# A graph kernel of six gather-and-sum stages: sums handed over by groups, a reordered prologue, codes fetched earlier

### What is the reference?

```python
# layer 0: attention with two projections      (stage e0)
messages = h_fwd[src] * direction[:, 0:1] + h_rev[src] * direction[:, 1:2]
scores = leaky_relu(einsum('ef,hf->eh', messages, attn_forward[0]), 0.2)
exp_scores = exp(scores - scores.max(axis=0, keepdims=True))
norm = exp_scores / (segment_sum(exp_scores, dst, N)[dst] + 1e-10)
outs = [segment_sum(messages * norm[:, hd:hd + 1], dst, N) for hd in range(H)]
# layer 1: top 32 of each row, mean over dst    (stage e1)
neigh = segment_sum(_maxk(feat @ W_neigh, 32)[src], dst, n) / maximum(deg, 1.0)[:, None]
# layer 2: 16 relations, forward and backward   (stages e2f, e2b)
m_forward  = typed_pass(feat, Wf, forward_bias, src, dst, etypes, norm_f, n)    # sums by dst
m_backward = typed_pass(feat, Wb, backward_bias, dst, src, etypes, norm_b, n)   # sums by src
# layer 3: two attentions over rows = src       (stages e3a, e3b)
att = exp(clip(einsum('ehd,ehd->eh', q, k), -10.0, 10.0))
agg = segment_sum((att / (segment_sum(att, rows, n)[rows] + 1e-08))[..., None] * v, rows, n)
```

### What was edited?

Sums go over by groups (halves of a group in e2b, e3a and e3b), two groups of products have room in PSUM (two tiles share a bank), one-hots are built two groups ahead, and waits of DVE on its own semaphores become drains. e0 sums a column of ones too, which gives e1 its degrees; e1 gathers 256 columns and no column of ones. In the prologue the bins are counted in an unrolled loop with two masks, PE makes first the product that the tile starts need, POOL no longer clears the accumulator, and DVE does so later. The placed codes are read before the queue waits for `pf_done` and loads the backward weights.

```diff
-        def sum_tile(pe, s, n, h, k, bank, banks, width, rhs):
-            after(pe, of(s, "tile_added"), tiles0[s] + n * G + k - banks + 1)
-            nc.tensor.matmul(ps[:, bank + k, 0:width], onehot[:, h, k, :], rhs,
-                             start=True, stop=True).then_inc(sem(of(s, "tile_sum")), 1)
+        def sum_group(pe, s, n, h, width, rhs):
+            sums, adds = G // SUMS[s], G // ADDS[s]
+            for k in range(G):
+                if k % adds == 0:
+                    if s == "e2b":
+                        after(pe, "group_added", adds0[s] + max(2 * n + k // 2 - 2, 0))
+                    else:
+                        after(pe, of(s, "group_added"), adds0[s] + max(n - 1, 0))
+                last = nc.tensor.matmul(sum_of(s, n, k, width), onehot[:, h, k, :], rhs(k), start=True, stop=True)
+                if k % sums == sums - 1:
+                    last.then_inc(sem(of(s, "group_sum")), 1)
...
         def sum_dve(dve, s, slots, words, block, width, loop=groups):
+            for n in range(AHEAD):
+                next_one_hot(dve, s, slots, words, n)
             def body(n, h):
-                later = not isinstance(n, int) or n > 0
-                if later:
-                    add = adder(dve, s, block, n - 1, 0, width)
-                    add(0)
-                after(dve, "tile_sum", tiles0[s] + G * (n - R + 1))
-                one_hot(dve, s, slots, words, n, h)
-                if later:
-                    for k in range(1, G):
-                        add(k)
+                next_one_hot(dve, s, slots, words, n + AHEAD)
+                add_group(dve, s, block, n, width)
             loop(dve, body)
...
         def count_bin(dve, b):
-            kbf, mask, scan, rank = scratch_gd
-            nc.vector.tensor_scalar(mask, kbf, iota[:, bass.ds(b, 1)], 0.0, ALU.is_equal, ALU.add,
-                                    accum_out=cnt[:, bass.ds(b, 1)]).then_inc(sem("gd_count"), 1)
-            dve.wait_ge(sem("gd_count"), b + 1)
+            kbf, *_ = scratch_gd
+            mask = scratch_gd[1 + b % 2]
+            after(dve, "gd_count", b - 1)
+            nc.vector.tensor_scalar(mask, kbf, iota[:, b:b + 1], 0.0, ALU.is_equal, ALU.add,
+                                    accum_out=cnt[:, b:b + 1]).then_inc(sem("gd_count"), 1)
...
-            with dve.Fori(0, BINS) as b:
+            for b in range(BINS):
                 count_bin(dve, b)
...
+                codes_placed(sp)
+                tiles = codes.rearrange("r w -> (r w)")[0:T * P].rearrange("(t p) -> t p", p=P)
+                full_t = T // P * P
+                weight(codes_t[:, 0:T // P, :], tiles[0:full_t, :].rearrange("(k t) p -> t k p", t=P), "codes_loaded")
+                weight(codes_t[0:T - full_t, T // P, :], tiles[full_t:T, :], "codes_loaded")
                 sp.wait_ge(sem("pf_done"), 1)
                 weight(bias[:, 1, :], bias_b.rearrange("(a n) -> a n", a=1).partition_broadcast(P), "pb_loaded")
                 rk_b = rel_b.rearrange("r (k p) c -> k p r c", p=P)
                 for q in range(PAIRS):
-                    if q == 12 // 2:
-                        codes_placed(sp)
...
                     for k in range(2):
                         weight(rel_res[2 * q + k].rearrange("p (r c) -> p r c", r=2), rk_b[k, :, 2 * q:2 * q + 2, :], "pb_loaded")
...
             pool.sem_inc(sem("gd_scattered"), 1)
-            pool.wait_ge(sem("gd_done"), 1)
-            pool.memset(acc[:, :], 0.0).then_inc(sem("acc_clear"), 1)
             pool.wait_ge(sem("attr_ranged"), 1)
             pool.wait_ge(sem("table_stored"), TABLE_STORED["d0"])
...
-            dve.wait_ge(sem("acc_clear"), 1)
+            link(nc.vector.memset(acc[:, :], 0.0))
+            dve.wait_ge(sem("table_stored"), TABLE_STORED["d0"])
+            link(nc.vector.memset(msgA[:, :, :, W0:W0D], 1.0))
```

More of the change, by code:

```diff
@@ L137, in gnn_program @@
         here_sum = ps[:, 4, 0:P]
-        here = {"e1": here_sum, "e2f": iota[:, :], "e2b": here_sum, "e3a": iota[:, :], "e3b": iota[:, :]}
+        here_back = ps[:, 6, 0:P]
+        here = {"e1": here_sum, "e2f": iota[:, :], "e2b": here_back, "e3a": iota[:, :], "e3b": iota[:, :]}
         x3 = x_sb[:, :].rearrange("p (b c) -> p b c", c=C)
@@ L230, in gnn_program @@
         groups0 = {s: NG * n for s, n in turn.items()}
-        tiles0 = {s: T * n for s, n in turn.items()}
+        SUMS, ADDS = dict.fromkeys(turn, 1) | dict.fromkeys(["e2b", "e3a", "e3b"], 2), dict.fromkeys(turn, 1) | {"e2b": 2}
+        sums0 = {s: sum(NG * SUMS[x] for x in STAGES[:n]) for s, n in turn.items()}
+        adds0 = {s: sum(NG * ADDS[x] for x in STAGES[:n]) for s, n in turn.items()}
+        onehots0 = {s: NG * (n - 1) for s, n in turn.items() if n > 0}
         def of(s, name):
@@ L254, in rows_summed @@
         def rows_summed(pool, s):
-            return lambda n, h: after(pool, "tile_sum", tiles0[s] + G * (n - R + 1) if n >= R else 0)
+            return lambda n, h: after(pool, "group_sum", summed(s, n - R) if n >= R else 0)
         def rows_scored(pool, s):
@@ L278, in tile_blocks, with summed, sum_of @@
             return numbers
-        def adder(dve, s, block, n, bank, width, whole=False):
+        def summed(s, n):
+            return sums0[s] + SUMS[s] * (n + 1)
+        def sum_of(s, n, k, width):
+            if s in ("e0", AGAIN):
+                return ps[:, G * (n % 2) + k, 0:width]
+            if s == "e2b":
+                return ps[:, (2 * n + k // 2) % 3 * 2 + k % 2, 0:width]
+            first_bank = 4 if s in ATTENTIONS else 0
+            at = k % 2 * 256
+            return ps[:, first_bank + n % 2 * 2 + k // 2, at:at + width]
@@ L282, in adder @@
+        def adder(dve, s, block, n, width, before=None):
             of_tile = tile_blocks(block, n, mybir.EngineType.DVE)
+            sums, adds = G // SUMS[s], G // ADDS[s]
             def add(k):
                 b = of_tile[k]
[L286 to L290, removed]
@@ L291, in adder @@
-            return add
-        def add_tiles(dve, s, block, n, bank, width):
-            add = adder(dve, s, block, n, bank, width)
+                if k % sums == 0:
+                    after(dve, of(s, "group_sum"), sums0[s] + SUMS[s] * n + k // sums + 1)
+                if before is None:
+                    dve.drain()
+                else:
+                    before(k)
+                added = nc.vector.tensor_tensor(acc[:, bass.ds(b * width, width)], acc[:, bass.ds(b * width, width)],
+                                                sum_of(s, n, k, width), ALU.add)
@@ L295, in add_tiles, with add_group @@
+                if k % adds == adds - 1:
+                    added.then_inc(sem(of(s, "group_added")), 1)
+                return added
+            return add
+        def add_group(dve, s, block, n, width):
+            add = adder(dve, s, block, n, width)
             for k in range(G):
                 add(k)
-        def sum_tile(pe, s, n, h, k, bank, banks, width, rhs):
-            after(pe, of(s, "tile_added"), tiles0[s] + n * G + k - banks + 1)
-            nc.tensor.matmul(ps[:, bank + k, 0:width], onehot[:, h, k, :], rhs,
-                             start=True, stop=True).then_inc(sem(of(s, "tile_sum")), 1)
+        def sum_group(pe, s, n, h, width, rhs):
+            sums, adds = G // SUMS[s], G // ADDS[s]
+            for k in range(G):
+                if k % adds == 0:
+                    if s == "e2b":
+                        after(pe, "group_added", adds0[s] + max(2 * n + k // 2 - 2, 0))
+                    else:
+                        after(pe, of(s, "group_added"), adds0[s] + max(n - 1, 0))
+                last = nc.tensor.matmul(sum_of(s, n, k, width), onehot[:, h, k, :], rhs(k), start=True, stop=True)
+                if k % sums == sums - 1:
+                    last.then_inc(sem(of(s, "group_sum")), 1)
@@ L305, in sum_pe @@
         def sum_pe(pe, s, width, loop=groups):
             def body(n, h):
-                after(pe, "tile_onehot", groups0[s] + n + 1)
+                after(pe, "tile_onehot", onehots0[s] + n + 1)
                 after(pe, f"rows_ready{h}", gathered(s, n, h))
-                for k in range(G):
-                    sum_tile(pe, s, n, h, k, 0, G, width, rows[:, h * G + k, 0:width])
+                sum_group(pe, s, n, h, width, lambda k: rows[:, h * G + k, 0:width])
             loop(pe, body)
+        AHEAD = 2
@@ L313, in sum_dve, with next_one_hot @@
+        def next_one_hot(dve, s, slots, words, n):
+            if n < NG:
+                after(dve, "group_sum", summed(s, n - R) if n >= R else 0)
+                one_hot(dve, s, slots, words, n, n % R)
         def sum_dve(dve, s, slots, words, block, width, loop=groups):
+            for n in range(AHEAD):
+                next_one_hot(dve, s, slots, words, n)
             def body(n, h):
-                later = not isinstance(n, int) or n > 0
-                if later:
-                    add = adder(dve, s, block, n - 1, 0, width)
```

(121 more changed lines are left out.)

53 lines of the change are left out of this document (24 added, 29 removed).

### Where does the old version spend its time?

How to read it: one execution, slowest core, us unless ns; L and a number is a source line. 1 busy time by engine, 2 the same in 40 slices (tenths; PEclk the granted TensorE clock), 3 DMA queues, 4 the chain that set the end, 5 groups by cost and what they waited for, 6 DMA issues and landing times.

```text
span 7299.9 us, 80105 instructions
## 1 busy us (share of the span) xinstructions
PE 4693.0 (64%) x17709; PEld 3332.8 (46%) x17709; DVE 4473.6 (61%) x11317; ACT 1213.8 (17%) x4097; POOL 5192.8 (71%) x5325
## 2 busy tenths in 40 slices
PE   4555555555555796777776655556666666766666
PEld 3343333233333343444444434335666565656665
DVE  6777666877775433555555444445666666666665
ACT  4655555000000100000000000002111112111113
POOL 4777775377777776777776777775777774777774
PEclk7767666777777898999998877777888887888887
DMA  3332222233333465555554333333333333333333
GB/s 99 59 57 54 51 51 41 77 105 105 105 102 97 102 166 137 158 158 157 159 157 117 105 105 105 105 105 85 104 104 104 103 104 84 104 104 104 104 104 78
DMA packets 499431, 753.21 MB, mean 103 GB/s; under 512 B 217890, under 2 KB 351256, under 8 KB 498712
## 3 DMA queue, kind: packets, MB, share of 16 engines
q0 software_dynamic: 236352, 604.00, 30.1%
q1 hardware_dynamic: 262616, 144.15, 7.2%
HBM read 622.95 MB, written 124.79 MB: 102 GB/s over the span
## 4 chain that ended last, share of the span: by engine, by line
PE 34%; issue 26%; POOL 15%; DMA 9%; DVE 7%; SPq 6%; ACT 3%; DVEq 1%; POOLq 0%; ACTq 0%
PE ps L301 23%; POOL rows L249 15%; PE ps L2069 5%; SPq L1502 4%; PE ps L996 4%; DMA rows<-table,slots_d 3%; DMA rows<-table3b,slots_s 3%; DMA rows<-table3a,slots_s 2%; DVE acc L289 2%; DVE msg L1442 1%; ACT msg L687 1%; ACT big L675 1%; SPq L1498 1%; DMA table2f<-big 1%; DVEq L289 0%
## 5 line engine op out<-in xcount | busy, mean ns | idle before, releaser
L289 DVE TENSOR_TENSOR acc<-acc,ps 128x257 f32 (+3 forms) x4992 | 1875.2, 376 | 1324.5 <-PE ps L301 1139.4
L301 PE MATMUL ps<-rows,onehot 128*128 128x257 f32 (+1 forms) x4992 | 1594.8, 475 | 1215.4 <-issue 1070.6
L249 POOL DMA_INDIRECT rows<-table,slots_d x1664 | 1668.5, 1003 | 645.2 <-issue 474.5
L301 PEld LDWEIGHTS ps<-rows,onehot 128*128 128x128 f32 x4992 | 1114.6, 235 | 1778.9 <-issue 1501.7
L301 PE MATMUL ps<-msg,onehot 128*128 128x136 f32 (+1 forms) x4992 | 1321.6, 427 | 549.2 <-ACT msg L687 442.8
L301 PEld LDWEIGHTS ps<-msg,onehot 128*128 128x128 f32 x4992 | 1007.9, 259 | 852.9 <-issue 604.5
L249 POOL DMA_INDIRECT rows<-table3a,slots_s x832 | 808.5, 972 | 269.8 <-issue 194.9
L249 POOL DMA_INDIRECT rows<-table3b,slots_s x832 | 806.1, 969 | 270.3 <-issue 196.8
L249 POOL DMA_INDIRECT rows<-table2b,slots_s x832 | 796.1, 957 | 271.6 <-issue 221.7
L249 POOL DMA_INDIRECT rows<-table2f,slots_d x832 | 788.0, 947 | 273.7 <-issue 196.5
L1421 DVE TENSOR_TENSOR big<-ps,rows 128x512 f32<-128x512 f32 x416 | 287.8, 692 | 735.6 <-DMA rows<-table3a,slots_s 367.1
(11 more groups left out here) (308 smaller groups left out, 4563.8 us busy)
## 6 DMA issues: line engine op xcount, KB each, us to landing
table2f<-big SPq DMA_DIRECT2D x80, 640.0 KB, 4.8
table2b<-msg SPq DMA_DIRECT2D x200, 256.0 KB, 2.3
rows<-table,slots_d POOLq DMA_INDIRECT x1664
slots_d<-recs_d SPq DMA_DIRECT2D x832, 2.5 KB
rows<-table2f,slots_d POOLq DMA_INDIRECT x832
rows<-table2b,slots_s POOLq DMA_INDIRECT x832
rows<-table3a,slots_s POOLq DMA_INDIRECT x832
rows<-table3b,slots_s POOLq DMA_INDIRECT x832
```

The source lines that it names most:

```text
L249: nc.gpsimd.indirect_dma_start(out=rows[:, j, 0:width], out_offset=None, in_=table[:, :], in_offset=bass.IndirectOffsetOnAxis(ap=slots[:, ...
L289: nc.vector.tensor_tensor(acc[:, bass.ds(b * width, width)], acc[:, bass.ds(b * width, width)], ps[:, bank + k, 0:width], ALU.add).then_in ...
L301: nc.tensor.matmul(ps[:, bank + k, 0:width], onehot[:, h, k, :], rhs, start=True, stop=True).then_inc(sem(of(s, "tile_sum")), 1)
```

### How fast was the old version?

| | before |
|---|---|
| median of 3 runs | 7304.52 us |
| the profiled execution | 7301.62 us, span 7299.9 us |
| POOL busy | 5192.8 us (71%) |
| PE busy | 4693.0 us (64%) |
| DVE busy | 4473.6 us (61%) |
| ACT busy | 1213.8 us (17%) |
| granted clock of PE, mean of the span | 0.812 of full speed |
| chain of waits: PE, issue, POOL, DMA, DVE | 34%, 26%, 15%, 9%, 7% |

### Did it help?

Faster: a run takes 0.97% less time than it did.

The kernel after takes 7228.64 us (median of six runs, 7227.27 to 7239.45) against 7303.15 us before in the same comparison (7293.79 to 7307.97): a ratio of 0.9903, with a 95% interval from 0.989 to 0.9915. It is 74.5 us faster.

The account below looks back on a forecast made before the run. The prediction took POOL's gathers to set the pace, about 1040 us a stage, with gains only between stages: 18 us (codes) + 14 (prologue) + 9 (tails) = 41 us, giving 7264 us, range 7245 to 7288 us.

Parts of the forecast that it names:

- the first one: Gather stages: a gather takes 0.95 us plus 0.3 us of issue, so 832 fill about 1040 us whatever PE and DVE do.
- The prologue: Before the first gather: unrolled counting, needed product first, skipped copies and no POOL memset bring that gather about 14 us earlier.
- The codes: Start of e2f: codes read ahead of twelve weight loads arrive as POOL's ring fills, saving 18 us of its 20.56 us standstill.
- The tails: Ends of e2b and e2f: some 5 us with two groups in PSUM, and about 4 us, 9 us together.
- The way to the other side: e2f: low granted clock, PE 0.5 us a group behind POOL, about 100 us lost, some 7365 us; slower by over 0.2%: 0.05.
- the hand-over by groups: Inside gather stages: lies off POOL's path and can pay only between stages, where POOL stands still.

Follow-up runs that it names:

- e2b: Not a run: the kernel's fourth gather stage, 1048.3 us from first to last gather before the change, 1048.0 us after.
- e3a: Not a run: a gather stage of the kernel, 1060.7 us from first to last gather before the change, 1061.0 us after.
- e3b: Not a run: the kernel's last gather stage, 1058.3 us from first to last gather before the change, 1060.6 us after.
- e0: Not a run: the kernel's first gather stage, 1123.1 us from first to last gather before the change, 1073.8 us after.
- e1: Not a run: the kernel's second gather stage, 1060.7 us from first to last gather before the change, 1057.7 us after.
- e2f: Not a run: the kernel's third gather stage, sharing PE with the backward table; 1060.5 us from first to last gather before the change, 1056.4 us after.

### Why was the prediction wrong?

The prediction was 7264 us in a range from 7245 to 7288 us; the kernel took 7228.64 us, 74.5 us less than before where 41 us had been forecast. The direction was right, the size was not.

**The step that failed was the first one: that a gather takes 0.95 us plus 0.3 us of issue in every stage, whatever DVE does.** It was read from two rows at the end of the fourth stage. The first stage, e0, needed 1123.1 us for its 832 gathers, 1.35 us each, and not the 1040 us that the argument gave it. Its own first and last gather said so, and the median of its gathers, 0.947 us, hid it: most were short, and a third of them lasted up to 1.46 us. A gather that starts while DVE runs an operation with both operands in SBUF does not get on until that operation ends. Before the change 123 gathers of e0 started inside one 0.69 us multiplication and lost 52.6 us; after it, 12 did and lost 2.6 us. e0 fell to 1073.8 us. These 49.3 us are the main cause of the measured outcome and more than the whole miss.

**What in the change did it are the drains of DVE in e0**, which stand where DVE waited on its own semaphores and which the prediction had at nothing. They are dearer: DVE sits idle for 0.17 us ahead of each of 820 additions. That moves the multiplication. Before, it started when ACT had finished its part, a fixed time after rows had landed, and 120 times of 206 just ahead of the next gather; after, DVE comes to it later and does not wait (12.3 us of waiting for ACT instead of 327.4 us). The kernel before with these drains alone took 7258.1 us against 7300.91 us, with e0 at 1081.1 us; the kernel after with the drains of e0 turned back into waits on semaphores took 7290.37 us against 7294.69 us of before, with e0 at 1128.8 us. Whether a gather is hit is a matter of phase: DVE was held back, and POOL lost less. Nothing in the change was made for this, so that the phase fell well was luck; which of the drains in e0 shifts it was not tested.

**The prologue was right.** Forecast were 14 us, since PE can count only once it has finished the first table. PE's counting product came at 53.11 us instead of 62.22 us, right behind that table, and the first gather came 15.3 us earlier, at 75.06 us instead of 90.37 us.

**The codes were sized wrong.** Forecast were 18 us from an earlier read. POOL's standstill shrank from 20.56 to 8.49 us, and from 20.97 us when the read was put back late. The forecast left out that the last placed codes take 8.53 us to land before they can be read: counted from the first gather of e2f, the read began 9.7 us earlier and its data were there 12 us earlier, not 18 us. And the one-hots of e2f, whose operands both lie in SBUF, now met some gathers, which took 8.0 us back. The stage became 4.1 us shorter.

**The tails were wrong.** Forecast were 9 us behind e2f and e2b, since two groups of sums have room in PSUM. The gaps did not change (19.5 and 19.7 us, 67.0 and 67.5 us). Behind e2f GpSimd does not wait for a sum but for the last store of the backward table to land, 18.5 us before and 18.8 us after. At the end of e2b, where the last sum had been put down to PE and DVE taking turns, they had not been: PE lost 2.8 to 2.9 us between the last groups to nothing that the profile shows, in both kernels. What that time is stays open.

**The way to the other side, a low granted clock in e2f, did not come.** The granted clock there was 0.97 before and 0.97 after.

That the hand-over by groups is worth nothing inside a stage held in the stages where nothing else moved: e2b, e3a and e3b spanned 1048.3, 1060.7 and 1058.3 us before and 1048.0, 1061.0 and 1060.6 us after.

### What carries over to other kernels?

Where GpSimd's gathers set the pace, take the time of a gather from each stage, as its span divided by its count, and never from a median or from two rows of another stage. Then look at what VectorE runs when a long one starts: operations with both operands in SBUF hold it up, and an operand in PSUM, or another start of the operation, frees it. An edit that only moves an engine off the path in time can be worth more than one that makes it do less.

### What did the runs show of the hardware?

- Only an operation that is already running when the gather starts delays it. With one operand of the same 0.69 us operation moved from PSUM to SBUF, a gather that started 0.04 us into it took 1.46 us instead of 0.94 us, and e1 grew from 1057.7 to 1088.9 us. A gather already under way when such an operation began kept its 0.94 us.
- When the two begin almost together, the operation is the one held up, and only for a moment: one of e0 before began at 521.37 us, 0.03 us ahead of a gather, and took 0.75 us instead of 0.69 us, while the gather took its 0.94 us. The 774 operations with both operands in SBUF that began over 0.05 us into a gather of that stage and ended inside it were none of them over 0.01 us longer than usual.
- The length of a delayed gather follows from the timeline to about 0.01 us: the end of the operation and then 0.82 us. It holds for long operations too. After e2f, DVE multiplies 6400 columns from 3844.49 to 3851.31 us, and the gather that began at 3847.57 us took 4.57 us: it ended at 3852.14 us, 0.83 us behind the operation.
- A memset of 6600 columns on DVE, 5.56 us long, left the gathers beside it at 0.94 to 0.95 us.
